# Three banks for the attention scores, and the mixing products moved into the shared work banks

**Profile.** One profiled execution on the slowest core, in us unless ns is written; L12 is line 12 of the kernel. 1 busy time (PEld: TensorE's weight loads), 2 busy tenths in 40 slices (PEclk: granted clock), 3 DMA queues, 4 the chain that ended last, 5 costly groups with the idle time before them and its releaser, 6 DMA issues.

```text
span 1058.0 us, 27552 instructions
## 1 busy us (share of the span) xinstructions
PE 1000.2 (95%) x9287; PEld 891.4 (84%) x9287; DVE 892.4 (84%) x2387; ACT 798.8 (75%) x2111; POOL 537.3 (51%) x697
## 2 busy tenths in 40 slices
PE   5989999997899999999999999999999999999995
PEld 4758998986679889889888988988898899889875
DVE  4767666665589989999999999999999999999993
ACT  2455555553498888888898888988888888888882
POOL 1310000000388658766875786596678749765420
PEclk9779999999799999999999999999999999999997
DMA  6654654444146975787688769667766876778785
GB/s 172 181 159 162 202 179 152 144 149 158 50 86 109 160 147 107 141 163 137 125 148 164 115 121 176 134 120 141 155 133 128 171 139 107 145 123 142 138 157 111
DMA packets 390742, 149.39 MB, mean 141 GB/s; under 512 B 343776, under 2 KB 380128, under 8 KB 390624
## 3 DMA queue, kind: packets, MB, share of 16 engines
q1 hardware_dynamic: 389712, 147.50, 65.9%
q10 hardware_dynamic: 912, 0.39, 0.1%
HBM read 47.19 MB, written 16.78 MB: 60 GB/s over the span
## 4 chain that ended last, share of the span: by engine, by line
PE 65%; DVE 6%; issue 2%; ACT 1%; POOL 1%; POOLq 0%; DVEq 0%
PE bank L1052 34%; PE bank L1084 13%; PE bank L1138 10%; PE bank L1090 5%; DVE split L1038 3%; PE bank L1094 2%; DVE probs L1010 1%; PE bank L1070 0%; ACT probs L951 0%; PE bank L1073 0%; PE bank L1072 0%; POOL q_tok L787 0%; POOL q_turn L781 0%; ACT split L960 0%; POOL q_turn L782 0%
## 5 line engine op out<-in xcount | busy, mean ns | idle before, releaser
L951 ACT ACTIVATE probs<-probs,neg_max 128x128 f32<-128x128 f32 (+3 forms) x512 | 290.9, 568 | 42.7 <-DVE neg_max L1010 39.7
L1010 DVE CUSTOM_DVE_ANT_0 probs<-bank,mask 128x128 f32<-128x128 f32 (+3 forms) x512 | 248.0, 486 | 48.4 <-PE bank L1052 39.0
L1038 DVE SCALAR_TENSOR_TENSOR split<-probs,split 128x768 f16<-128x768 f32 (+1 forms) x256 | 275.4, 1076 | 0.2 <-ACT split L960 0.2
L1052 PE MATMUL bank<-keyt_h,qt_h 128*128 128x256 f32 (+2 forms) x512 | 193.9, 379 | 15.2 <-DVE neg_max L1010 14.1
L781 POOL TENSOR_TENSOR q_turn<-q_tok,cos 128x256 f32<-128x256 f32 x124 | 119.8, 966 | 152.8 <-ACT q_tok L934 138.6
L960 ACT ACTIVATE split<-probs 128x768 f16<-128x768 f32 (+1 forms) x256 | 189.0, 739 | 0.2 <-DMA turned<-split 0.2
L1052 PE MATMUL bank<-keyt_h,qt_l 128*128 128x256 f32 (+2 forms) x512 | 166.0, 324 | 0.0
L1052 PE MATMUL bank<-keyt_l,qt_h 128*128 128x256 f32 (+2 forms) x512 | 165.2, 323 | 0.0
L1138 PE MATMUL bank<-lat,turned 128*128 128x64 f16 x3840 | 135.4, 194 | 5.1 <-issue 5.1
L1138 PEld LDWEIGHTS bank<-lat,turned 128*128 128x128 f16 x3840 | 120.3, 98 | 11.6 <-issue 5.9
L1052 PEld LDWEIGHTS bank<-keyt_h,qt_h 128*128 128x128 f32 x512 | 96.6, 189 | 33.7 <-DVE neg_max L1010 24.7
(11 more groups left out here) (130 smaller groups left out, 2499.9 us busy)
## 6 DMA issues: line engine op xcount, KB each, us to landing
w_in<-in_L_ffn_w SPq DMA_DIRECT2D x18, 1024.0 KB, 6.5
xs<-xt_scratch SPq DMA_DIRECT2D x16, 512.0 KB, 5.0
x_in<-in_L_attn_hidden_states SPq DMA_DIRECT2D x8, 512.0 KB, 4.5
xt_scratch<-xt_h SPq DMA_DIRECT2D x8, 512.0 KB, 7.1
xt_scratch<-xt_l SPq DMA_DIRECT2D x8, 512.0 KB, 8.2
z_scratch<-z SPq DMA_DIRECT2D x16, 256.0 KB, 7.7
turned<-split SPq DMA_TRANSPOSE x256, 3.5
gate<-z_scratch SPq DMA_DIRECT2D x8, 512.0 KB, 4.7
```

Of the source, the lines that this page charges most:

```text
L951: act.activation(span, span, ACT.Exp, scale=-1.0, bias=neg_max[:, t:t + 1], accum_out=sums[:, h % 2, t:t + 1]).then_inc(s_probs, 1)
L1010: dve.tensor_tensor_reduce(out=probs[:, h % 2, home(t)], in0=score_bank[s % 2][:, 0:N], in1=mask[:, SEQ - N:SEQ], scale=-SCALE, scalar=-NE ...
L1038: dve.scalar_tensor_tensor(split[:, h % 2, 1, cols], probs[:, h % 2, cols], P_SCALE, split[:, h % 2, 0, cols], ALU.mult, ALU.subtract).the ...
L1052: ins = pe.matmul(ps, a, w, start=(first and i == 0), stop=(last and i == 2))
```

**Timings so far.**

| what | before |
|---|---|
| time, median of 3 | 1059.36 us (1058.23 to 1063.2) |
| the profiled execution's own time, and its span | 1059.8 us, 1058.0 us |
| TensorE matmul busy (PE) | 1000.2 us, 95% |
| TensorE weight load busy (PEld) | 891.4 us, 84% |
| VectorE busy (DVE) | 892.4 us, 84% |
| ScalarE busy (ACT) | 798.8 us, 75% |
| GpSimd busy (POOL) | 537.3 us, 51% |
| mixing products (line 1138), first to last start | 306.3 to 1046.9 us |
| one step's three score products (line 1052), mean of each | 379, 324, 323 ns |
| mean of the read of a score tile by VectorE (line 1010) | 486 ns, x512 |
| mean of the split of a head's part by VectorE (line 1038) | 1076 ns, x256 |

**Reference program.**

```python
xn = _layernorm(x)                        # x: 8 batches, 512 tokens, 256 wide
q_a = xn @ q_a_w.T                        # 192 query latents
q = rmsnorm(q_a, q_a_ln_w) @ q_b_w.T      # 16 heads, 128 + 64 (rotary) each
kv_a = xn @ kv_a_w.T                      # 64 key/value latents + 64 rotary
kv = rmsnorm(c_kv, kv_a_ln_w) @ kv_b_w.T
scores = einsum('bhqd,bhkd->bhqk', q_full, k_full) * SCALING
attn = softmax(where(causal, scores, min))
s = einsum('bhqk,bhkd->bhqd', attn, v).reshape(...) @ o_w.T
g = silu(ffn(xn, w1, b1, w2, b2))         # eight experts of 64 tokens per batch
x = x + s * g
```

**Modification.** The scores get banks 0 to 2 in turn, the projected output banks 3 and 4, and there is no bank for mixing alone. A head's mixing products become one more job, "mix", at the same step as before (13 of its head), ahead of any other job of that step; it takes the next work bank in turn, and VectorE alone reads it, one step later. The list has thus four jobs for each head where it had three, on three banks. Counts of what ScalarE has copied leave the mixing jobs out.

```diff
-    score_bank, out_bank, mix_bank = bank[0:2], bank[2:4], bank[4]
+    score_bank, out_bank = bank[0:3], bank[3:5]
     WORK = (5, 6, 7)
...
+        timed += [(UNITS * b + TILES * h + MIX, ("mix", b, h)) for h in range(HEADS)]
+
+    timed.sort(key=lambda job: (job[0], job[1][0] != "mix"))
...
-                    sp.wait_ge(s_mix, n + 1)
+                    if n >= 4:
+
+                        sp.wait_ge(s_work, number["mix", (n - 4) // HEADS, (n - 4) % HEADS] + 1)
...
-                    act.wait_ge(s_scores_free, 2 + u + 1)
+                    act.wait_ge(s_scores_free, len(score_bank) + u + 1)
...
+                if kind == "mix":
+                    h = HEADS * b + at
+                    dve.wait_ge(s_work, n + 1)
+                    dve.wait_ge(s_inv, h + 1)
+                    dve.tensor_tensor(mixed[:, at // 2 % 2, :, at % 2 * KV_LORA:(at % 2 + 1) * KV_LORA],
+                                      ps[:, 0:TILES * KV_LORA].rearrange("p (t c) -> p t c", c=KV_LORA),
+                                      inv_sums[:, h % 4, :].unsqueeze(2).to_broadcast([P, TILES, KV_LORA]),
+                                      ALU.mult).then_inc(s_work_free, 1)
+                    return
...
-                h = head_at(s, MIX + 1)
-                if h is not None:
-                    dve.wait_ge(s_mix, 4 + h + 1)
-                    dve.wait_ge(s_inv, h + 1)
...
+                elif kind == "mix":
+                    h = HEADS * b + at
+                    pe.wait_ge(s_hi_turned[h % 2], 16 + 16 * (h // 2 + 1))
+                    pe.wait_ge(s_lo_turned[h % 2], 16 + 16 * (h // 2 + 1))
+                    for t in range(TILES):
+                        for k in range(t + 1):
+                            row = b % 2 * TILES + k
+                            for i, (part, of) in enumerate(((0, 0), (0, 1), (1, 0))):
+                                ins = pe.matmul(ps[:, t * KV_LORA:(t + 1) * KV_LORA],
+                                                turned[:, h % 4, part * SPAN + START[t] + k, :], lat[:, row, of, :],
+                                                start=(k == 0 and i == 0), stop=(k == t and i == 2))
...
-                    three(score_bank[s % 2][:, 0:N], qt_h[:, g % 2, j, rows], qt_l[:, g % 2, j, rows],
+                    three(score_bank[s % len(score_bank)][:, 0:N], qt_h[:, g % 2, j, rows], qt_l[:, g % 2, j, rows],
```

More of the change, by code:

```diff
@@ L703, in attend @@
     s_lo_turned = [sem("probs_lo_turned_even"), sem("probs_lo_turned_odd")]
-    s_mix = sem("head_mixed")
     s_inv = sem("inverse_sums_ready")
-    s_mix_free = sem("mix_bank_free")
     s_work = sem("work_bank_ready")
@@ L718, in attend @@
     s_qtok = sem("queries_turned")
-    BY_SCALAR = ("latent", "query")
+    BY_SCALAR, BY_VECTOR = ("latent", "query"), ("mix",)
     jobs = [("latent", 0, 0), ("latent", 0, 1), ("flip", 0, 0), ("latent", 0, 2), ("flip", 0, 1), ("latent", 0, 3),
@@ L739, in attend @@
         timed += [(UNITS * b + 2 * TILES * j + MIXED_TURN, ("mixedT", b, j)) for j in range(PAIRS)]
-    timed.sort(key=lambda job: job[0])
+        timed += [(UNITS * b + TILES * h + MIX, ("mix", b, h)) for h in range(HEADS)]
+    timed.sort(key=lambda job: (job[0], job[1][0] != "mix"))
     STEPS = UNITS * BATCH + OUT_STEPS[-1] + 1
@@ L750, in attend @@
     freed = [sum(job[0] not in BY_SCALAR for job in jobs[:n + 1]) for n in range(len(jobs))]
+    copied = [sum(job[0] not in BY_VECTOR for job in jobs[:n + 1]) for n in range(len(jobs))]
     HEAD_COUNT = BATCH * HEADS
     def left(n):
-        return (s_work_hi, n + 1) if jobs[n][0] in BY_SCALAR else (s_work_free, freed[n])
+        return (s_work_hi, copied[n]) if jobs[n][0] in BY_SCALAR else (s_work_free, freed[n])
     def queries_before(b, g):
@@ L778, in rotate @@
         tok = q_tok[:, g % 2, t, :, KV_LORA:]
-        engine.wait_ge(s_work_hi, number["query", b, (g, t)] + 1)
+        engine.wait_ge(s_work_hi, copied[number["query", b, (g, t)]])
         engine.wait_ge(s_qtok, done + 1)
@@ L871, in root @@
             def root(n, b, t):
-                pool.wait_ge(s_work_hi, n + 1)
+                pool.wait_ge(s_work_hi, copied[n])
                 pool.tensor_scalar(rms[:, t % 2, :], mean_sq[:, t % 2, :], RMS_EPS, None, ALU.add).then_inc(s_eps, 1)
@@ L953, in _ @@
                 for n in at_step[s]:
-                    take(n)
+                    if jobs[n][0] not in BY_VECTOR:
+                        take(n)
                 for part, cols in enumerate(PARTS):
@@ L970, in take @@
                 ps = bank[home_of[n]]
-                dve.wait_ge(s_work_hi, n + 1)
+                if kind == "mix":
[7 more added lines that the diff above has]
+                    return
+                dve.wait_ge(s_work_hi, copied[n])
                 if kind == "flip":
@@ L986, in _ @@
             dve.wait_ge(s_rope, 32)
-            for free, count in ((s_scores_free, 2), (s_probs, 4), (s_mix_free, 1), (s_out, 2), (s_lo, 4),
+            for free, count in ((s_scores_free, len(score_bank)), (s_probs, 4), (s_out, 2), (s_lo, 4),
                                 (s_split, 1)):
@@ L1009, in _ @@
                     dve.wait_ge(s_probs, s + 1)
-                    dve.tensor_tensor_reduce(out=probs[:, h % 2, home(t)], in0=score_bank[s % 2][:, 0:N],
+                    dve.tensor_tensor_reduce(out=probs[:, h % 2, home(t)], in0=score_bank[s % len(score_bank)][:, 0:N],
                                              in1=mask[:, SEQ - N:SEQ], scale=-SCALE, scalar=-NEG,
@@ L1090, in make @@
                         ins = pe.transpose(ps[:, t * P:(t + 1) * P], q_tok[:, g % 2, t, j, :], ident[:, :])
+                elif kind == "mix":
[9 more added lines that the diff above has]
+                                                start=(k == 0 and i == 0), stop=(k == t and i == 2))
                 else:
-                    pe.wait_ge(s_mix_free, 1 + HEADS * b + 2 * at + 2)
+                    pe.wait_ge(*left(number["mix", b, 2 * at + 1]))
                     for t in range(TILES):
@@ L1095, in make @@
                 ins.then_inc(s_work, 1)
-            pe.sem_inc(s_mix, 4)
             for n in range(FIRST):
@@ L1104, in _ @@
                     g, j = h // GH, h % GH
-                    if s < 2:
+                    if s < len(score_bank):
                         pe.wait_ge(*left(max(n for n in range(FIRST) if home_of[n] == s)))
@@ L1128, in _ @@
                             ins.then_inc(s_projected, 1)
[L1129 to L1141, removed]
                 for n in at_step[s]:
```

**Outcome.** The edit cost 1.1% of the run time.

| | time, median | ratio to the kernel before | 95% interval |
|---|---|---|---|
| before | 1059.36 us | | |
| after | 1071.68 us (1069.65 to 1074.44) | 1.0106 | 1.0077 to 1.0135 |

The change made the kernel slower by 1.1%, 12 us. The work is the same. In the same seven stretches of 60 us as the earlier trace rows, TensorE was busy 402.93 us where it had been busy 411.23, and VectorE 385.47 where it had been 397.20: both do less in the same time, so both wait more.

A forecast was written before the change was run, and what follows sets the result against it. The prediction took TensorE and VectorE together to bound the attention stage. Of about 15 us to be won with a third score bank, half would go in the work banks, leaving some 8 us: 1051 us, range 1040 to 1065 us.

The forecast's parts named there:

- That VectorE and TensorE hold each other up at the score banks, and a third bank gives room: Attention stage: a score tile's weight load waits 17.4 us for VectorE, VectorE 27.0 us for scores; a third bank gives room.
- About 15 us is the most that can come back: Over the 740 us of mixing products, TensorE's idle 2.1% is 15.5 us, so about 15 us is the most gain.
- Half of the gain goes: Work banks: where a flip or latent job falls beside the mixing, a job waits; half the gain goes, some 8 us remain.
- the hold of 5.1 us that the prediction took: Work banks: a query transpose holds its bank from 606.24 to 611.31, 5.1 us.
- The stated way to the other side: Work banks: waits of about 1 us in each of 64 heads with five jobs outweigh the gain, about 1070 us; chance 0.18.

**Why the prediction was wrong.**

The prediction was 1051 us, a gain of 8 us; the kernel took 1071.68 us against 1059.36.

**The main cause.** The mixing products were put among the jobs that take three PSUM work banks in turn, and this lap became too short: a flip or a query job now got the bank of a query transpose that VectorE had not read yet, and TensorE stood until it had. With the sharing alone and two score banks the kernel took 1069.4 us against 1060.73; with the sharing and a fourth work bank it took 1059.06 us, the time of before. The third score bank alone, with a bank of its own left to mixing, took 1042.5 us (it gets that bank by no longer keeping the two halves of the projected output apart, so it is no kernel to use). So the change threw away a gain of 18 us and lost 9 to 12 us besides.

**That VectorE and TensorE hold each other up at the score banks, and a third bank gives room:** right. The score tiles' wait for a bank fell from 24.7 to 0.5 us in the changed kernel. But TensorE issues in order: what it no longer waited for at a score tile it waited for a little later, at a flip or a query, 30.3 us in 600 us against 17.4 us at the score tiles before. The third bank's lead couldn't be used, since the work banks allowed a smaller one. That is why sharing cost 9 us with two score banks and 29 us with three (1071.68 against 1042.5): the two waits don't add, the tighter one sets the time.

**"About 15 us is the most that can come back":** too low; 18 us came back. The term was TensorE's idle time, 8.77 of 420 us, taken over 740 us. From the profile before to that of the third score bank alone, the span fell by 17.5 us (1058.0 to 1040.5), while TensorE's matmul busy time fell by 11.7 us, from 1000.2 to 988.5, for the same products. Only 5.8 us of the 17.5 were idle time. The page of that run:

```profile
PE 988.5 (95%) x9287; PEld 888.0 (85%) x9287; DVE 878.3 (84%) x2387; ACT 792.5 (76%) x2111; POOL 540.7 (52%) x697
```

The Trainium skill says in "Perfetto Trace Analysis", section "Identifying the Most-Contended Engine", that the matmul busy share is not a good measure of how close TensorE is to its roofline, and names the weight loads' busy share among what to use instead. The trace agrees in that the weight loads come closer, though they fall short as well: from 400 to 1000 us the matmuls were busy for 589.39 us before and 594.93 us with the third bank alone, 0.9% more, and the weight loads for 535.70 and 544.97 us, 1.7% more, where the time of a batch (from one reciprocal of VectorE to that 16 heads later, mean of batches 2 to 6) fell from 95.02 to 92.60 us, 2.5%.

**"Half of the gain goes" in the work banks:** this is the step that failed, mis-sized by a factor of four: some 7 us estimated, 29 us measured on top of the third score bank. It was an even share where the trace allowed a comparison, place by place, of two times: how long a job holds its bank, and how soon the third job after it, which gets that bank next, is due. The place had been named rightly (a flip beside the mixing, behind a query transpose that VectorE reads late), but not priced.

In the kernel before, the third job after a query transpose came at the earliest 3.36 us after the transpose's start, and the tightest place left 0.12 us. The mixing job in between brings the next user of the bank one job nearer. With the sharing and four work banks, where no flip or query waited, the third job after a query transpose was a flip in 21 heads and came 2.47 to 2.73 us after the transpose's start, while VectorE's read of the transpose ended 2.89 to 3.48 us after it: with three banks each of them would have had to wait, for 12.6 us in all. With three banks all these 21 flips waited, 12.7 us in all in the changed kernel. One of the 21, with four banks, where the flip (L1074) starts before the transpose (L1094) has been read (L994):

```profile
612.46 0.60 PE L1094 MATMUL bank<-ident,q_tok 128*128 128x128 f32 x4
...
614.92 0.14 PEld L1074 LDWEIGHTS bank<-ident,q_lat 128*128 128x128 f32 x1
...
614.95 0.69 DVE L994 TENSOR_TENSOR qt_l<-bank,qt_h 128x512 fp32r<-128x512 f32 x1
```

The queries behind a query transpose waited only with three score banks, 18.3 us in all in the changed kernel; with two, no query waited for that read. Averages would not have shown it: the hold of 5.1 us that the prediction took was one of the 6 longest of 128 in the trace before, the median was 3.45 us, and three banks at four jobs to a head of 5.8 us come round in 4.35 us on average. The list has four jobs a head only in the mean; a head has three to five, and within a head they lie close together.

**The stated way to the other side,** waits in the heads with five jobs outweighing the gain at about 1070 us, is what happened, and was given a chance of 0.18. Its total was close, its place only half right. The heads with five jobs are 21, not 64 (three of the four flips in seven batches; a latent job falls in a head without a mixed pair): with the flips moved off the mixing job's step the changed kernel took 1057.65 us, 14 us less (4 us less in the kernel before, where they wait for no bank). The rest sits in the queries behind a query transpose, in heads with four jobs, too.

Open: why moving the flips by a step helps the kernel before by 4 us, and what the 4 us are by which three score banks and four work banks, with mixing in the turn (1046.65 us), stay behind three score banks with a separate mixing bank (1042.5 us). For the first, VectorE's splits took a mean of 1045 ns there against 1076 ns, 8 us in all over 256, which may be part of it; that isn't shown. For the second, the spans of the two profiled executions differ by 2.5 us (1043.0 and 1040.5), and 2.1 us of that lie ahead of the first mixing product (306.0 and 303.9 us).

**What to carry to other kernels.**

Before a buffer is taken away from a ring, or a job is added to it, compare two times from the trace for each job that holds its buffer long: how long it holds it, from the producer's start to the end of the last read, and how soon after that start the job that gets the buffer next will be due. Compare them where the jobs lie closest, and not by their means. Here the mean lap of 4.35 us was longer than the median hold of 3.45 us, and still 21 flips came due some 2.5 us after the start of a hold of 2.9 to 3.5 us, and such waits outdid the bank won. The slack of two rings in one engine's order didn't add here: the third score bank was worth 18 us with a mixing bank of its own, 12 us beside four shared work banks (1059.06 against 1046.65) and nothing beside three (1069.4 against 1071.68).

**What the runs showed of the hardware.**

A TensorE that waits is partly shown as busy in these profiles, whose matmul ends are modelled. For the same 9287 matmuls the profile had 1000.2 us busy before and 988.5 us with the third score bank alone, though the instructions' own times hardly changed: the first product of a score tile took a mean of 379 ns before and 370 ns there, 4.5 us in all over 512, and no other large group moved by more than about 1 us. What shrinks is the time that they cover. Matmuls overlap: the query products of 0.39 us started 0.23 us apart (630.97, 631.20 and 631.43 us with the third bank alone), so by these numbers a wait of up to 0.16 us between two of them leaves no idle time, and a longer one shows up to that much too short. A bound on a gain that was worked out from idle time alone was therefore too low here: 5.8 us of the 17.5 were idle time.

VectorE's split of a head's part (the second of its 16-bit halves) took a mean of 1076 ns before, 1039 ns after and 1027 ns with the third score bank alone, with the same shapes. VectorE's busy time is thus no fixed floor here either: it was 892.4 us before and 878.3 us in the fastest run. A split's time goes with what GpSimd runs beside it. In the trace before, all nine splits of 512 columns with no GpSimd instruction beside them took 0.66 us, the 68 that mostly overlap GpSimd's second product of the queries' rotation (line 782) took a mean of 1.19 us, and six that started 0.3 to 0.4 us after its product of the gate (line 906) took 2.49 to 2.65 us. Each of these six ended 0.55 us after the product. Two that started 0.4 us ahead of the product took 0.66 us. With the third score bank alone all seven such splits started ahead of it and took 0.66 us, and the longest of any took 1.8 us. First a pair of the kernel before, then one with the third score bank alone:

```profile
649.50 2.38 POOL L906 TENSOR_TENSOR gate<-aside,gate 128x1024 f32<-128x1024 f32 x1
...
649.94 2.49 DVE L1038 SCALAR_TENSOR_TENSOR split<-probs,split 128x512 f16<-128x512 f32 x1
```

```profile
639.66 0.66 DVE L1038 SCALAR_TENSOR_TENSOR split<-probs,split 128x512 f16<-128x512 f32 x1
...
640.06 2.52 POOL L906 TENSOR_TENSOR gate<-aside,gate 128x1024 f32<-128x1024 f32 x1
```

So a shift of the schedule by under 1 us changes VectorE's time by which of the two instructions starts first; no run changed that by itself.
